# Sharing the last tile's epsilon, normalising and store between VectorE and ScalarE

**Profiler page.** The page is one execution under the profiler, slowest core; times in us unless marked ns, Lnnn a source line. Parts: engine busy times, 40 slices in busy tenths (PEclk is TensorE's granted clock), DMA queues, the critical chain, the costliest instruction groups (busy, mean ns, idle before and its releaser), DMA issues.

```text
span 373.5 us, 9937 instructions
## 1 busy us (share of the span) xinstructions
PE 364.9 (98%) x3827; PEld 317.0 (85%) x3827; DVE 280.3 (75%) x773; ACT 180.2 (48%) x371; POOL 145.7 (39%) x108
## 2 busy tenths in 40 slices
PE   8999989999999999999999999999999999999994
PEld 5787888988989898898989889898988989898893
DVE  1559998677785867778586777858677786877956
ACT  1656717255182724618263461816347181625562
POOL 1603931715235171522617143261714327141814
PEclk9999999999999999999999999999999999999998
DMA  7995005453453555344355534546553444550033
GB/s 233 351 333 173 26 4 183 168 177 112 146 172 101 183 168 177 99 151 158 118 183 168 172 101 130 166 133 183 168 153 114 126 160 149 170 170 4 2 128 129
DMA packets 43268, 55.48 MB, mean 149 GB/s; under 512 B 10352, under 2 KB 37488, under 8 KB 43248
## 3 DMA queue, kind: packets, MB, share of 16 engines
q1 hardware_dynamic: 42448, 54.30, 45.8%
q10 hardware_dynamic: 800, 0.90, 0.7%
HBM read 42.61 MB, written 12.58 MB: 148 GB/s over the span
## 4 chain that ended last, share of the span: by engine, by line
PE 98%; DVE 1%; POOL 0%; ACT 0%; issue 0%
PE banks L463 28%; PE banks L465 27%; PE banks L464 26%; PE banks L517 7%; PE banks L483 7%; PE banks L557 2%; PE banks L546 1%; PE banks L567 0%; ACT gt_sb L713 0%; PE banks L602 0%; PE banks L578 0%; DVE stats L847 0%; DVE xt_sb L842 0%; POOL rstd L1142 0%; DVE onehot L833 0%
## 5 line engine op out<-in xcount | busy, mean ns | idle before, releaser
L1132 POOL TENSOR_TENSOR y_sb<-y_sb,wob_sb 128x1536 f32<-128x1536 f32 x15 | 52.9, 3524 | 84.7 <-DVE y_sb L864 73.7
L764 ACT CAST z_hi<-banks 128x512 fp32r<-128x512 f32 x48 | 26.6, 588 | 94.2 <-PE banks L517 88.5
L842 DVE TENSOR_TENSOR y_sb<-banks,y_sb 128x384 f32<-128x384 f32 x60 | 33.4, 556 | 43.7 <-PE banks L465 43.7
L463 PE MATMUL banks<-wo_hi,hs_hi 128*128 128x384 f32 x180 | 60.6, 337 | 1.1 <-DVE y_sb L842 1.1
L464 PE MATMUL banks<-wo_lo,hs_hi 128*128 128x384 f32 x180 | 60.5, 336 | 0.0
L465 PE MATMUL banks<-wo_hi,hs_lo 128*128 128x384 f32 x180 | 60.5, 336 | 0.0
L463 PE MATMUL banks<-z_hi,gcn_hi 128*128 128x512 f32 x144 | 58.3, 405 | 0.0
L463 PE MATMUL banks<-xt_hi,m_hi 128*128 128x512 f32 x144 | 57.2, 397 | 0.0
L465 PE MATMUL banks<-xt_hi,m_lo 128*128 128x512 f32 x144 | 56.4, 392 | 0.0
L465 PE MATMUL banks<-z_hi,gcn_lo 128*128 128x512 f32 x144 | 56.4, 392 | 0.0
L1120 POOL TENSOR_TENSOR xt_lo<-xt_sb,xt_hi 128x1536 fp32r<-128x1536 f32 x15 | 53.4, 3558 | 7.4 <-ACT xt_hi L707 7.4
(11 more groups left out here) (103 smaller groups left out, 615.3 us busy)
## 6 DMA issues: line engine op xcount, KB each, us to landing
x_sb<-in_x_dram SPq DMA_DIRECT2D x16, 768.0 KB, 4.7
xt_sb<-in_x_t_dram SPq DMA_DIRECT2D x15, 768.0 KB, 6.5
y_sb<-in_x_dram SPq DMA_DIRECT2D x15, 768.0 KB, 4.5
out_dram<-y_sb SPq DMA_DIRECT2D x30, 384.0 KB, 2.5
adj_sb<-in_adj_dram SPq DMA_DIRECT2D x32, 64.0 KB, 3.1
xt_sb<-in_x_t_dram SPq DMA_DIRECT2D x2, 384.0 KB, 6.4
xt_sb<-in_x_dram SPq DMA_DIRECT2D x1, 768.0 KB, 5.4
w2t_sb<-in_w_t_dram SPq DMA_DIRECT2D x3, 192.0 KB, 4.6
```

What stands on the lines that cost most here:

```text
L463: pe.matmul(acc, a_hi, b_hi, start=first, stop=False)
L764: act.copy(by_graph(z_hi[:, f, :]), mixed(f)).then_inc(zhi, 1)
L842: dve.tensor_tensor(y_home(g, slot)[:, q, :], out_bank(g, q)[:, 0:HID], y_home(g, slot)[:, q, :], ALU.add).then_inc(added, 1)
L1132: pool.tensor_tensor(y_home(g, slot), y_home(g, slot), wob_sb[:].rearrange("p (o n) -> p o n", o=1).to_broadcast([P, PAIRS, HID]), ALU.add ...
```

**Timings so far.**

| what | us |
|---|---|
| median of 3 runs (375.86 to 376.65) | 376.55 |
| the profiled execution's own time | 375.37 |
| its span | 373.5 |
| TensorE busy | 364.9 (98%) |
| VectorE, ScalarE, GpSimd busy | 280.3, 180.2, 145.7 |
| VectorE normalises the third tile: start, duration | 369.30, 0.45 |
| last store: issued at, issue takes | 370.97, 0.37 |
| last store: from issue to landing | 2.0 |
| SyncE's three tile stores: issue to landing, shortest, median, longest | 1.9, 1.9, 2.4 |

**Reference program.**

```python
def _layernorm(x, axis=-1, eps=1e-05):
    m = jnp.mean(x, axis=axis, keepdims=True)
    v = jnp.var(x, axis=axis, keepdims=True)
    return (x - m) / jnp.sqrt(v + eps)
...
        relevance = jnp.sum(hi_t * hj_t, axis=-1)
        masked = jnp.where(adj, relevance, NEG)
        A = jax.nn.softmax(masked, axis=2)
        h_syn = h
        for _ in range(1):
            aggregated = jnp.einsum('bij,bjd->bid', A, h_syn)
            h_syn = jax.nn.relu(aggregated @ gcn_w + gcn_b)
        return h_syn @ Wo_w + Wo_b
    x = _layernorm(x + _L0_gnn_ref(x, adj, ...), axis=-1)
```

**Modification.** Epsilon for the fourth tile of the last group is added by VectorE, which also makes the negated mean. The third tile is normalised by ScalarE, with a shift made by GpSimd. Of the fourth tile VectorE normalises columns 0 to 255 and SyncE stores them; ScalarE normalises columns 256 to 383 in two steps, first adding the negated mean, then multiplying by the factor, and stores them itself.

```diff
--- before.py
+++ after.py
@@ -49,6 +49,7 @@
 NEG = 1.0e9
 EPS = 1e-5
 WARM_UP = 384, 384, 192
+SHARE = 256
 
 
 def gnn_layernorm_kernel(nc, x, x_t, adj, adj_t, edge, biases, w1_t, w2_t, gcn_w, wo_w, wo_b, out):
@@ -142,6 +143,7 @@
         eps_sb = sb("eps_sb", [P, 3 * PAIRS])
         rstd = sb("rstd", [P, 3 * PAIRS])
         nmr = sb("nmr", [P, 3 * PAIRS])
+        nmean = sb("nmean", [P, 1])
 
 
         adj_max = sb("adj_max", [P, PAIRS, NODES], I32)
@@ -270,6 +272,10 @@
         y_ready = sem("y_ready")
         nmr_ready = sem("nmr_ready")
         y_end = sem("y_end")
+        veps_end = sem("veps_end")
+        nmean_ready = sem("nmean_ready")
+        centred = sem("centred")
+        tail_ready = sem("tail_ready")
 
 
         kinds_ready = sem("kinds_ready")
@@ -370,7 +376,7 @@
 
             return g // 2 if isinstance(g, int) else (g - slot) // 2
 
-        STORES = [HALVES * (GROUPS // 2), HALVES * (GROUPS // 2 - 1) + PAIRS]
+        STORES = [HALVES * (GROUPS // 2), HALVES * (GROUPS // 2 - 1) + PAIRS + 1]
 
         block = ctx.enter_context(nc.Block())
 
@@ -434,11 +440,10 @@
 
             run(sp, body)
             for q in range(PAIRS - 1):
-                if q < HALVES:
-                    sp.wait_ge(y_end, q + 5)
-                else:
-                    sp.wait_ge(y_ready, HALVES * (LAST - 2) + q - 1)
+                sp.wait_ge(y_end, q + 5)
                 sp.dma_start(out_rows[LAST][:, q], y_home(LAST, 1)[:, q]).then_inc(stored[1], 16)
+            sp.wait_ge(y_ready, HALVES * (LAST - 2) + 1)
+            sp.dma_start(out_rows[LAST][:, PAIRS - 1, 0:SHARE], y_home(LAST, 1)[:, PAIRS - 1, 0:SHARE]).then_inc(stored[1], 16)
             again = is_general(sp)
 
             for slot in range(2):
@@ -804,10 +809,16 @@
             run(act, body)
             normalise_last(LAST - 1, 0, 2, (0, 1))
             normalise_last(LAST - 1, 0, 3, (2, 3))
-            for q in range(HALVES):
+            for q in range(PAIRS - 1):
                 normalise_last(LAST, 1, q + 4, (q,))
-            act.wait_ge(y_ready, HALVES * (LAST - 1))
-            act.dma_start(out_rows[LAST][:, PAIRS - 1], y_home(LAST, 1)[:, PAIRS - 1]).then_inc(stored[1], 16)
+            end, at = y_home(LAST, 1)[:, PAIRS - 1, SHARE:HID], column(LAST, PAIRS - 1)
+            act.wait_ge(nmean_ready, 1)
+            act.activation(end, end, ACT.Identity, bias=nmean[:, 0:1]).then_inc(centred, 1)
+            act.wait_ge(rstd_ready, LAST + 5)
+            act.wait_ge(centred, 1)
+            act.activation(end, end, ACT.Identity, bias=zero[:, 0:1], scale=rstd[:, at:at + 1]).then_inc(tail_ready, 1)
+            act.wait_ge(tail_ready, 1)
+            act.dma_start(out_rows[LAST][:, PAIRS - 1, SHARE:HID], end).then_inc(stored[1], 16)
 
             with act.If(is_general(act)):
                 with act.Fori(0, TOKENS // P) as n:
@@ -1013,13 +1024,18 @@
                 residual(LAST, 1, q)
                 dve.wait_ge(statd, PAIRS * LAST + q + 1)
                 moments(LAST, (q,))
-            normalise(LAST, 1, LAST + 4, (2,))
+            end, at = y_home(LAST, 1)[:, PAIRS - 1, :], column(LAST, PAIRS - 1)
+            dve.wait_ge(aggrd, LAST + 5)
+            dve.tensor_scalar(veps[:, at:at + 1], mv[:, at, 1:2], EPS, None, ALU.add).then_inc(veps_end, 1)
+            dve.tensor_scalar(nmean[:], mv[:, at, 0:1], -1.0, None, ALU.mult).then_inc(nmean_ready, 1)
 
             dve.wait_ge(rowmax_mm, 1)
             dve.tensor_reduce(all_max[:], score[0:1, 0:P], AX_X, ALU.max).then_inc(allmax_ready, 1)
             dve.wait_ge(allmax_ready, 1)
             dve.tensor_scalar(general[:], all_max[:], 1.0, None, ALU.is_gt).then_inc(general_ready, 1)
-            normalise(LAST, 1, LAST + 5, (PAIRS - 1,))
+            dve.wait_ge(rstd_ready, LAST + 5)
+            dve.tensor_scalar(end[:, 0:SHARE], end[:, 0:SHARE], mv[:, at, 0:1], rstd[:, at:at + 1],
+                              ALU.subtract, ALU.mult).then_inc(y_ready, 1)
 
             with dve.If(is_general(dve)):
                 dve.memset(ones[:], 1.0)
@@ -1191,10 +1207,12 @@
                     split_x(g + 2, par)
 
             run(pool, body)
-            for q in range(PAIRS):
+            for q in range(PAIRS - 1):
                 inverse_std(LAST + 2 + q, LAST, slice(q, q + 1))
-                if q < HALVES:
-                    shift(LAST + 2 + q, LAST, (q,))
+                shift(LAST + 2 + q, LAST, (q,))
+            end = slice(column(LAST, PAIRS - 1), column(LAST, PAIRS - 1) + 1)
+            pool.wait_ge(veps_end, 1)
+            pool.tensor_tensor(rstd[:, end], veps[:, end], mhalf[:, end], ALU.pow).then_inc(rstd_ready, 1)
 
             with pool.If(is_general(pool)):
                 with pool.Fori(0, TOKENS // P) as n:
```

**Forecast.** TensorE is busy for 98% of the span and its work stays; a serial chain on the last 128x384 tile sets the end. The sum was 376.55 - 0.24 = 376.3 us, range 375.8 to 376.8.

**After the run.** About level: a run takes 0.16% less time than it did.

The changed kernel took 375.35 us (median of 14 runs, 374.81 to 376.10), the kernel before 376.19 us in its 14 runs (375.47 to 376.65). The ratio is 0.9984, with a 95% interval of 0.9977 to 0.9991: by it the kernel is faster by 0.60 us of 376.19 (0.34 to 0.87 us). The medians themselves lie 0.84 us apart.

The account below looks back on a forecast made before the run.

Parts of the forecast that it names:

- a tail of 0.24 us was gained, too little to see: Serial end after TensorE's last product: last store issued near 370.73 us instead of 370.97, gaining 0.24 us (0.06%).
- both halves of the last store land within the same 2 us: After the last issue: both parts of the fourth tile's store should land within the same 2 us.
- the time would be 376.3 us, from 375.8 to 376.8: Whole kernel: 376.55 us less 0.24; chance 0.85 of staying within 0.2%, 0.09 of being faster by more.
- epsilon on VectorE gives 0.24 us: Fourth tile: adding epsilon on VectorE takes 0.14 us, not GpSimd's 0.34; power starts near 369.63 instead of 369.87.
- VectorE's 256 columns take 0.34 us and ScalarE's share ends last: Fourth tile: VectorE's share takes 0.34 us instead of 0.48, ending near 370.57; ScalarE's scaling ends near 370.70.
- ScalarE's centring: ScalarE's first step on 128 columns of the fourth tile: about 0.42 us, until 370.24, just behind the power.
- the third tile's store leaves in time: Third tile, normalised by ScalarE in 0.70 us until 369.80: its store leaves when it did before.
- The way to the other side: Two stores closely follow the third tile's; one lands in 2.4 us or later, centring held up: about 377.4 us; slower, chance 0.06.

**Why the prediction was wrong.**

**What caused the measured gain.** The serial end of the kernel became 0.3 us shorter, because VectorE no longer normalises the third tile beside GpSimd's short operations on the fourth, and adds epsilon itself. All times here are counted from one mark, the start of VectorE's last addition. The last store is issued at 2.75 us in all four traces of the changed kernel and at 2.95 to 2.96 in three traces with the old end; the span ends at 5.1 to 5.2 us in place of 5.5. The two halves of the change need each other: with epsilon alone moved to VectorE the store came 0.06 us earlier, with the third tile alone moved to ScalarE 0.14, with both and no split 0.22, with the whole change 0.21. The rest of the first measured 0.60 us is not located. From about 51 us to the mark all eleven traces are equal to 0.02 us, and the start before that varies by itself: the mark came at 368.01 to 368.95 us with the old end and at 368.38 to 368.80 with the changed kernel's. A kernel that only had an unused buffer more came out at a ratio of 0.9991 with the old end. Four series together give 0.3 to 0.7 us, so the tail's 0.3 us is the lower end of what the times allow.

**That a tail of 0.24 us was gained, too little to see: undersized.** The sum was a base of 376.55 us less a gain of 0.24, and both terms were mis-sized; the base comes in the next point, the gain here. I let both halves of the last store land within the same 2 us as before and took nothing off behind the issue. The issue came 0.21 us earlier, close to the 0.24 forecast, but the span's end came 0.3 us earlier, and the medians lay 0.84 us apart. Fourteen runs of each kernel then did separate them, though by 0.16% and so within the 0.2% that I had called likeliest. The Trainium skill ("DMA: Bandwidth & Descriptors", in its anatomy of one DMA, told there for the path through GpSimd) gives about 2.0 us as the fixed part of a transfer. These stores, issued by SyncE and ScalarE, took 1.7 us from issue to landing for the 128 KB share and 1.9 to 2.0 for the 64 KB share, so here the smaller one was not the sooner, and the larger one took less in all than that fixed part.

**That the time would be 376.3 us, from 375.8 to 376.8: missed by 0.95 us.** I built on three runs with a median of 376.55 us. Fourteen runs gave 376.19, so 0.36 us of the miss is the base. The range held room for the change's own uncertainty and hardly any for that of the median of three; runs of one and the same kernel spread over 1.2 us. The other 0.59 us is gain that I had not forecast, of which the traces show about 0.1 us; whether the rest is more than the scatter of such medians is open. With the base of fourteen runs the same sum would have given 375.95 us, still 0.6 above the measured time.

**That epsilon on VectorE gives 0.24 us: right only together with the third tile's move.** Here the mechanism was incomplete. The size came out near because the change also takes VectorE off the third tile, and the forecast had not counted on that: this much was luck. With epsilon alone moved, the power started as early as in the changed kernel, 1.64 us behind the mark (before: 1.86), but took 0.72 us beside VectorE's pass over the third tile in place of 0.55, and the store was issued at 2.90: a gain of 0.06. With the third tile alone moved to ScalarE, GpSimd's addition took 0.19 us in place of 0.33, and the store was issued at 2.82. I had read the 0.34 of the addition as its cost, and had not asked why the same operation takes 0.19 for the tile before it (367.90 us in the timeline). The Trainium skill ("SBUF — State Buffer", Who interferes with whom) says that VectorE and GpSimd share a pair of ports under an exclusive lock, which some forms of VectorE's operations take for their whole length. The trace agrees as far as that GpSimd's addition of before ended at 369.79 us, 0.04 behind the end of VectorE's pass, and was short without the pass. The power does not fit so simply: it became 0.17 us longer and ended 0.41 us behind the pass (370.97 less 370.56). That a pass beside them lengthens both is shown; by what means is not.

**That VectorE's 256 columns take 0.34 us and ScalarE's share ends last: half right.** VectorE needed 0.41 us for two thirds of the columns, against 0.48 for all. ScalarE's centring took 0.39 us (0.42 forecast), off the path, and its scaling 0.49 where the forecast left about 0.45. So the split does not move the issue: without it, with all else as in the changed kernel, the store was issued at 2.74 us beside 2.75, and the ratio was 0.9992 (0.9982 to 1.0003). The forecast had it in plain sight: it let the scaling end at 370.70 us, and a whole tile of 0.48 us begun 0.03 behind a power that ends at 370.19 ends at 370.70 too.

**That the third tile's store leaves in time: right.** ScalarE ended that tile at 1.82 us behind the mark (370.62 less 368.80), VectorE at 1.74 before; its store left 0.08 us later than before and was never last.

**The way to the other side existed, but not as I put it.** I named late landing through crowded stores, and about 377.4 us for it. The changed kernel did not meet it. A part of the change did, through an instruction transfer: with only the third tile moved, the kernel took 377.34 us (ratio 1.0033), because VectorE, freed of a pass, had the flag ready early. A 16 KB transfer of the instruction queue then began while the last store ran, lasted 1.35 us, and eight of the store's 128 packets, one sixteenth, passed only behind it. With the flag computed behind the last pass, and nothing else altered, the same kernel took 375.55 us. The changed kernel has nearly the same distance from its last issue to that transfer (1.49 us, 373.04 less 371.55; in the slow kernel 1.47) and escapes narrowly: the last packet of its last store started 0.03 us before the transfer did, and 0.05 in its three other traces. That the number of 377.4 was near the 377.34 us of this part of the change is chance.

**What to carry to other kernels.**

At a serial end, ask of each short GpSimd operation whether a VectorE pass runs beside it: taking the pass away was worth 0.14 us by itself, moving the operation alone 0.06, and both together 0.21 to 0.22. Before a last pass is split between two engines, compare one engine's whole pass with the other's smallest one; when ScalarE needs 0.49 us for 128 columns and VectorE 0.48 for 384, the split brings the last issue no earlier. For gains of a tenth of a per cent, measure in the trace from a mark in the chain, in more than one trace, and give the base of a forecast the scatter of its few runs.

**What the runs showed of the hardware.**

- Packets of the instruction queue share the DMA engines with the last stores. In the slow kernel a single 16 KB packet delayed a store's landing from 2.0 to 4.1 us: it began 1.47 us after the store's issue (372.44 less 370.97), when nine of the store's 128 packets had not started. When it came 2.4 us after the issue (374.2 less 371.78), nothing was lost. The edge is a matter of hundredths of a microsecond: in the changed kernel, and with epsilon alone moved, it began 1.5 us after the issue, 0.03 to 0.05 us behind the start of the store's last packet, and the stores landed in 1.9 to 2.0 us. The Trainium skill ("Runtime: NRT & Kernel Launch", Instruction fetch mechanics) says that a taken branch out of the loaded window makes the sequencer fetch the target by DMA, in blocks of 16 KB. The traces agree with the size, and with the order: the packet came 2.1 us after the flag in one kernel (374.2 less 372.11) and 2.6 in the other (372.4 less 369.86). Which engine fetched was not tried.
- TensorE's pace in the first products varies between executions of the same code, 0.64 or 0.32 us apart, with the moment at which the clock's record at 1.00 (2.4 GHz) begins: 3.91 to 6.60 us in the four traces of the changed kernel. The column of the granted clock reads 1.00 ahead of that record too, so the pace has to be read from the products. In the first traces of the kernel before and after it moved the end by 0.8 us, more than the change did; a still earlier rise gave a part back in waits before 51 us. What decides the moment was not tried.
- VectorE's pass over 384 columns (0.45 to 0.48 us) lengthens one-column operations of GpSimd beside it: the addition took 0.33 us in place of 0.19, the power 0.72 in place of 0.55. VectorE's reduction of one row for the flag (0.25 to 0.27 us) did not: with it partly beside the addition, that took 0.19, and with it beside the power of the changed kernel, that took 0.55.
